# Four recurrent layers on one core: order of the first steps, of the doubling of the rotations and of the weight splits changed

## The edit

- Step 0, ScalarE: the SiLU that makes `y` of unit 0 is issued ahead of the two copies of the late rows out of PSUM. TensorE does its transposes between the two halves of the late projection, not behind all of it.
- Step 0 centres W2 chunks 0 and 1 only (`center_weights`), step 1 chunks 2 and 3; their moves by ScalarE follow. Fewer filler matmuls (`keep_clock`): none in steps 1 and 2, three instead of four in steps 4 and 6.
- The rotations of layers 1 to 3 from 32 to 64, and those of layer 1 from 64 to 128, are doubled by GpSimd in step 0. VectorE does the rest: layer 1 from 128 to 256 in step 0, layer 2 in step 2 and layer 3 in step 4 from 64 to 256; none in step 1.
- `HIGHS` gets a fourth place (`late`: behind `y` in even steps, ahead of the scaling of the other unit). In even steps the opening pieces stand between the two variances, and there are 0, 1, 1 of them in steps 2, 4, 6 (before 1, 2, 2, behind both variances), with one in the late place. In odd steps 3, 5, 7 the opening pieces are two instead of one.

```diff
--- before.py
+++ after.py
@@ -909,7 +909,9 @@
         m_done = sem(ctx, "m_done")
         s_made = sem(ctx, "s_made")
         load_in = [sem(ctx, f"load_in{r}") for r in range(LOAD_RING)]
+        rot_steps = sem(ctx, "rot_steps")
         rot_dve_steps = sem(ctx, "rot_dve_steps")
+        late_rotations = sem(ctx, "late_rotations")
         eps_made = sem(ctx, "eps_made")
         hi_made = sem(ctx, "hi_made")
         lo_made = sem(ctx, "lo_made")
@@ -979,15 +981,15 @@
         PIECES = LOADS * SPLITS
 
 
-        HIGHS = {0: (0, 0, 3), 1: (0, 1, 2), 2: (1, 1, 0), 3: (1, 1, 2), 4: (2, 1, 0), 5: (1, 1, 2), 6: (2, 1, 0), 7: (1, 1, 0)}
+        HIGHS = {0: (0, 0, 0, 3), 1: (0, 0, 1, 2), 2: (0, 1, 1, 0), 3: (2, 0, 1, 1), 4: (1, 1, 1, 0), 5: (2, 0, 1, 0), 6: (1, 1, 1, 0),
+                 7: (2, 0, 1, 0)}
         POOL_LOWS = {1: (0, 1, 2), 2: (3, 4, 5), 3: (6, 7, 8), 4: (9, 10, 11), 5: (12, 13, 14, 15), 6: (16, 17, 18),
                      7: (19, 20, 21), 8: (23,)}
         DVE_LOWS = {7: 22}
         assert sum(sum(k) for k in HIGHS.values()) == PIECES
         assert sorted([n for k in POOL_LOWS.values() for n in k] + list(DVE_LOWS.values())) == list(range(PIECES))
 
-        ROTATIONS = {0: [(l, SEQ // 8, SEQ // 4) for l in range(EARLY_LAYERS, DEPTH)],
-                     1: [(1, SEQ // 4, SEQ)], 2: [(2, SEQ // 4, SEQ)], 4: [(3, SEQ // 4, SEQ)]}
+        ROTATIONS = {0: 1, 2: 2, 4: 3}
 
         def pool_lows(n):
 
@@ -1083,6 +1085,14 @@
                     biased_row(TILES - 1)
 
             pool.memset(eps_part[:], (EPS / DIM) ** 0.5).then_inc(eps_made, 1)
+            count = [0]
+
+            def step(*several):
+                for ins in several:
+                    count[0] += 1
+                    ins.then_inc(rot_steps, 1)
+                pool.wait_ge(rot_steps, count[0])
+
             for i in range(UNITS):
                 one, two = halves(i)
                 if first_leads(i):
@@ -1092,7 +1102,10 @@
                 if not first_leads(i):
                     row_rstd(0, one)
                 if i == 0:
+                    double(pool, step, rot, rotation_products, slice(EARLY_LAYERS, DEPTH), SEQ // 8, SEQ // 4)
                     late_row_rstd()
+                    double(pool, step, rot, rotation_products, slice(EARLY_LAYERS, EARLY_LAYERS + 1), SEQ // 4, SEQ // 2)
+                    pool.sem_inc(late_rotations, 1)
                 for n in POOL_LOWS.get(i, ()):
                     split_low(n)
                 if i >= UNITS - HALVES:
@@ -1319,8 +1332,9 @@
                 for part, conv in enumerate((conv_re[:], conv_im[:])):
                     dve.wait_ge(gain_made, 2 * one + part + 1)
                     dve.tensor_tensor(conv, gain[:, part], rot[:, part, l], ALU.mult).then_inc(conv_made, 1)
-                for layer, have, want in ROTATIONS.get(i, []):
-                    double_one(dve, step, rot, late_pair, layer, have, want)
+                if i in ROTATIONS:
+                    dve.wait_ge(late_rotations, 1)
+                    double_one(dve, step, rot, late_pair, ROTATIONS[i], SEQ // (4 if i else 2), SEQ)
                 if i == 3:
                     bias_level()
                 if i in DVE_LOWS:
@@ -1441,46 +1455,53 @@
             act.wait_ge(eps_made, 1)
             for i in range(UNITS):
                 one, two = halves(i)
-                opening, between, closing = HIGHS[i]
+                l = one // BATCH
+                opening, late, between, closing = HIGHS[i]
+
+                def first_silu():
+                    act.wait_ge(turned[0], one + 1)
+                    if one > 0:
+                        act.wait_ge(turned_y_made, one)
+                    act.activation(y, t_ps(0, one), ACT.Silu, bias=vec[:, l, LN1_B:LN1_B + 1],
+                                   scale=vec[:, l, LN1_W:LN1_W + 1]).then_inc(y_made, 1)
+
                 if first_leads(i):
                     variance(0, one)
-                if two is not None:
+                    for _ in range(opening):
+                        next_high()
+                    if two is not None:
+                        variance(1, two)
+                    if i == 2:
+                        move_weights(4)
+                    first_silu()
+                    if i == 0:
+                        for h in range(HALVES):
+                            act.wait_ge(late_counted, h + 1)
+                            act.activation(row[:, TILE_OF[LATE_TOKENS], half(h)], late_rows_ps[h], ACT.Copy).then_inc(late_rows_moved, 1)
+                        for k in range(2):
+                            move_weights(k)
+                    for _ in range(late):
+                        next_high()
+                    if two is not None:
+                        scaled_second(two)
+                        for _ in range(between):
+                            next_high()
+                        hidden_silu(two)
+                else:
                     variance(1, two)
-                if i == 1:
-                    move_weights(3)
-                if not first_leads(i):
+                    if i == 1:
+                        move_weights(2)
                     for _ in range(opening):
                         next_high()
                     variance(0, one)
-                if i == 0:
-                    for h in range(HALVES):
-                        act.wait_ge(late_counted, h + 1)
-                        act.activation(row[:, TILE_OF[LATE_TOKENS], half(h)], late_rows_ps[h], ACT.Copy).then_inc(late_rows_moved, 1)
-                if i == 2:
-                    move_weights(4)
-                if first_leads(i):
-                    for _ in range(opening):
-                        next_high()
-                else:
+                    if i == 1:
+                        move_weights(3)
                     scaled_second(two)
                     for _ in range(between):
                         next_high()
                     hidden_silu(two, [0])
-                l = one // BATCH
-                act.wait_ge(turned[0], one + 1)
-                if one > 0:
-                    act.wait_ge(turned_y_made, one)
-                act.activation(y, t_ps(0, one), ACT.Silu, bias=vec[:, l, LN1_B:LN1_B + 1],
-                               scale=vec[:, l, LN1_W:LN1_W + 1]).then_inc(y_made, 1)
-                if first_leads(i) and two is not None:
-                    scaled_second(two)
-                    for _ in range(between):
-                        next_high()
-                if i == 0:
-                    for k in range(3):
-                        move_weights(k)
-                if two is not None:
-                    hidden_silu(two, range(0 if first_leads(i) else 1, FC))
+                    first_silu()
+                    hidden_silu(two, range(1, FC))
                 for _ in range(closing):
                     next_high()
 
@@ -1583,11 +1604,12 @@
                         mm = pe.transpose(late_rows_ps[h][:, c * P:(c + 1) * P], late_kT[:, h * per + c], ident[:])
                     mm.then_inc(late_rows_turned, 1)
 
-            def late_project():
-
-                for c in range(KC):
+            def late_project(chunks):
+
+                for c in chunks:
                     mm = pe.matmul(late_proj_ps, late_kT[:, c], winc[:, c], start=(c == 0), stop=(c == KC - 1))
-                mm.then_inc(late_projected, 1)
+                if chunks[-1] == KC - 1:
+                    mm.then_inc(late_projected, 1)
 
             def wide(dst, x_hi_c, x_lo_c, at, start, stop, hs=range(HALVES), x_lo_at=None):
 
@@ -1691,26 +1713,33 @@
                 if i == 0:
                     first_of(0)
                     late_turn()
-                    late_project()
-                if i == 1:
-                    center_weights(3)
-                    pe.wait_ge(weights_made, 3)
-                    keep_clock(3, 6)
-                if i == 2:
-                    keep_clock(2, 6)
-                    center_weights(4)
-                if first_leads(i):
-                    if i > 2:
-                        keep_clock(4, 6)
+                    late_project(range(KC // 2))
+                    turn_normal(0, one)
+                    late_project(range(KC // 2, KC))
+                    state_before_mix(one)
+                    for k in range(2):
+                        center_weights(k)
+                    pe.wait_ge(late_items_made, 1)
+                    first_of(1)
+                    center_mix(one)
+                elif first_leads(i):
+                    if i == 2:
+                        center_weights(4)
+                    else:
+                        keep_clock(3, 6)
                     turn_normal(0, one)
                     state_before_mix(one)
-                    if two is not None:
-                        turn_normal(1, two)
-                        state_before_back(two)
-                        if i == 2:
```

(21 more changed lines are left out.)

## What the kernel has to compute

```python
h = tok(x)                                  # (16, 128, 1024), a state-space kernel
h = concatenate([h, txt], axis=1)           # (16, 256, 1024): 256 tokens of 1024
# attention stand-in, 4 layers of width 128:
g = layernorm(h) @ Win.T + bin              # 1024 -> 128
for l in range(4):
    y = silu(layernorm(g) * l1w + l1b)
    y = sconv(y, p, lc)                     # a scan over the tokens with a complex rate p = |p| * rotation
    g = g + y * scl
    y = layernorm(g) * l2w + l2b
    g = g + silu(y @ W1.T + b1) @ W2.T + b2 # 128 -> 512 -> 128
h = h + layernorm(g) @ Wout.T + bout        # 128 -> 1024
h = h + experts(layernorm(h))               # base 1024x1024 plus low rank of 2 of 8 experts
```

## The kernel as it stood

| | |
|---|---|
| time, median of 3 | 213.24 us (213.19 to 213.71) |
| the profiled execution | 213.3 us, its span 211.5 us (slowest core) |
| first instruction of the layers | 68.9 us into the span |
| last stage begins | about 134 us |
| PE / DVE / ACT / POOL busy | 84% / 68% / 56% / 56% of the span |
| granted TensorE clock, cores 0 to 7 | 0.976 to 0.984 |

### Its profile

The page is one execution under the profiler, slowest core; times in us unless marked ns, Lnnn a source line. Parts: engine busy times, 40 slices in busy tenths (PEclk is TensorE's granted clock), DMA queues, the critical chain, the costliest instruction groups (busy, mean ns, idle before and its releaser), DMA issues.

```text
span 211.5 us, 3480 instructions; the slowest of 8 cores (210.9 to 211.5 us)
## 1 busy us (share of the span) xinstructions
PE 178.1 (84%) x1124; PEld 154.8 (73%) x1124; DVE 144.3 (68%) x352; ACT 118.4 (56%) x302; POOL 118.8 (56%) x181
## 2 busy tenths in 40 slices
PE   0046597999995987898999899999999999999993
PEld 0035496898995886776777678798788888888882
DVE  0899999898994697986896647576846625824402
ACT  2899977969854487788779786562340040021000
POOL 3775999999987118447558869271490500410400
PEclk9999579999999999999999999999999999999998
DMA  4796000000000891098430000000002002002002
GB/s 85 185 318 226 2 2 3 0 0 3 0 0 0 214 272 29 13 272 229 139 112 28 2 0 5 2 0 3 0 0 99 3 0 99 0 2 94 9 0 99
DMA packets 4386, 13.46 MB, mean 64 GB/s; under 512 B 912, under 2 KB 1296, under 8 KB 4112
## 3 DMA queue, kind: packets, MB, share of 16 engines
q1 hardware_dynamic: 4368, 13.24, 21.3%
HBM read 11.14 MB, written 2.10 MB: 63 GB/s over the span
## 4 chain that ended last, share of the span: by engine, by line
PE 46%; DVE 6%; POOL 6%; issue 4%; ACT 4%; DVEq 0%; POOLq 0%; ACTq 0%
PE banks L1599 27%; PE banks L1559 5%; PE banks L1571 4%; POOL wf L1048 3%; PE banks L1642 2%; POOL l_rstd L1043 2%; PE banks L1527 2%; PE banks L1626 2%; ACT squares L1360 1%; PE banks L1537 1%; PE banks L1510 1%; POOL row L1056 1%; ACT y2l L1387 1%; PE banks L1640 1%; DVE banks L118 1%
## 5 line engine op out<-in xcount | busy, mean ns | idle before, releaser
L1599 PE MATMUL banks<-wf,x_hi 128*128 128x512 f32 x128 | 36.4, 400 | 0.0
L740 PE MATMUL k_ps<-xs,ys 128*128 128x128 f32 (+1 forms) x256 | 31.2, 282 | 3.3 <-POOL ys L386 2.4
L740 PEld LDWEIGHTS k_ps<-xs,ys 128*128 128x128 f32 x256 | 30.5, 199 | 4.1 <-issue 4.0
L1073 POOL TENSOR_TENSOR row<-row,kT 128x1024 f32<-128x1024 f32 x4 | 9.6, 2410 | 37.6 <-DVE conv_im L1201 37.6
L1599 PEld LDWEIGHTS banks<-wf,x_hi 128*128 128x128 f32 x128 | 23.3, 189 | 5.1
L1043 POOL TENSOR_TENSOR l_rstd<-var,minus_half 128x2 f32<-128x2 f32 x18 | 12.7, 706 | 21.4 <-ACT squares L1360 21.4
L1048 POOL TENSOR_TENSOR wf<-wf_raw,wf 128x472 fp32r<-128x472 f32 x18 | 20.9, 1191 | 0.0
L1599 PE MATMUL banks<-wf,x_lo 128*128 128x512 f32 x64 | 20.8, 396 | 0.0
L1559 PE MATMUL banks<-y2l,w 128*128 128x256 f32 x64 | 16.4, 390 | 1.7 <-ACT y2l L1387 1.4
L1360 ACT ACTIVATE squares<-banks,eps_part 128x128 f32<-128x128 f32 x36 | 12.9, 363 | 8.0 <-PE banks L1571 3.8
L386 POOL TENSOR_TENSOR ys<-w_im,n 128x512 f32<-128x512 f32 x16 | 17.0, 1068 | 0.4
(11 more groups left out here) (223 smaller groups left out, 432.1 us busy)
## 6 DMA issues: line engine op xcount, KB each, us to landing
wf_raw<-in_experts SPq DMA_DIRECT2D x6, 708.0 KB, 8.0
out<-row SPq DMA_DIRECT2D x8, 256.0 KB, 2.5
w_raw<-in_experts SPq DMA_DIRECT2D x2, 708.0 KB, 5.3
row<-in_txt SPq DMA_DIRECT2D x2, 512.0 KB, 6.6
w<-in_w_t SPq DMA_DIRECT2D x1, 1024.0 KB, 10.8
w_raw<-in_w_n SPq DMA_DIRECT2D x1, 1024.0 KB, 12.5
kT<-in_row_bias SPq DMA_DIRECT2D x2, 512.0 KB, 10.6
win_sb<-in_win_n SPq DMA_DIRECT2D x1, 512.0 KB, 4.4
```

Source lines behind the costliest of these rows:

```text
L740: mm = pe.matmul(to, y[:, r, part, h:h + 2].rearrange("p h b c -> p (h b c)"), x[:, r, h:h + heads].rearrange("p h b a -> p (h b a)"), sta ...
L1599: mm = pe.matmul(dst[:, half(h)], x, w, start=(start and k == 0), stop=(stop and k == 2))
```

## Forecast, written ahead of the run

No engine full, layers bound by a chain from TensorE through ScalarE, GpSimd, VectorE and back. Terms -0.5 - 0.35 + 0.3 + 0.05 = -0.5 us, leaning a little beyond: 212.6 us from 213.24, between 211.7 and 213.5.

## On the chip

Faster: a run takes 1.0% less time than it did.

The changed kernel takes 211.34 us (median of 4 runs, 211.26 to 211.49) where the kernel before took 213.31 us (213.19 to 213.71, 4 runs). The ratio is 0.9897, with a 95% interval of 0.9874 to 0.9921: 1.97 us less, and three times the 0.64 us that was forecast. The profiled execution of the slowest core has a span of 209.5 us, before 211.5 us. In some executions, of whatever kernel, the cores of one die show a lower granted clock and the time is some per cent longer; times and ratios here are of the executions without that.

A forecast was written before the change was run, and what follows sets the result against it.

The forecast's parts named there:

- Step 0: ScalarE's row copies leave the way of y; first squares of step 1 at 77.9 instead of 78.50; 0.5 us gained.
- Step 1: Doublings leave VectorE: up to 1.0 us, of which 0.35 kept, since ScalarE has move, y and late high part in a row.
- Steps 3, 5 and 7: A second opening high part of 0.52 us between two variances, where 0.49 us were idle; about 0.1 us lost each, 0.3 in all.
- The even steps: The opening part fills a similar gap, and shorter fillers give back nothing waited for; 0 to 0.1 us lost.
- The way to the other side: First weights' load late for ScalarE's high parts, no gain in step 0; 0.25 us lost in six steps; 214.0 us; slower 0.14.
- The last stage: The stage behind 134 us should keep its length and start earlier or later with the layers.

## Looking back

### Why the direction was right and the size wrong

The main cause of the gain: the first squares of step 1 come 0.96 us earlier, because the SiLU that makes y goes ahead of the row copies and the third centring of W2 is out of step 0. The normalisation behind those squares comes another 0.28 us earlier, since it no longer stands behind doublings on VectorE. And without doublings in step 1 the passage from step 1 to step 2 takes 0.66 us less. That is 1.90 of the 1.94 us by which the layers became shorter (62.93 to 60.99 us); the rest of the kernel kept its length.

The forecast was 212.6 us, in a range of 211.7 to 213.5 us; 211.34 us were measured. What failed is the price of ScalarE's queue: the forecast charged moves and high parts there at places where nothing waited for them. Its sum was 0.5 + 0.35 us gained in steps 0 and 1, less 0.35 us lost behind them, and it leaned 0.14 us beyond that. Measured were 1.24 and 0.66 us gained and nothing lost. All terms missed on the same side: 0.74, 0.31 and 0.35 us, 1.40 us together.

**Step 0: right in kind, mis-sized, and one cost wrong (0.5 us forecast, 1.24 measured).** The forecast said that y leaves its wait behind the row copies, that the first squares of step 1 then come at 77.9 us instead of 78.50, and that two moves of 0.60 us behind them, where there was one, fill most of the 0.64 us that ScalarE idled ahead of the scaling of the feed-forward half.

Two paths lead to the squares: y, scan and centring of the mix; and TensorE's centring of W2, ScalarE's moves and its three high parts. Before, the first ended last, and ScalarE waited 0.26 us for it. With y put back behind the copies the squares came 7.07 us after the first normalisation, with ScalarE idle for 1.22 us; with the third centring and its move put back in step 0 they came after 7.06 us, right behind the high parts; in the kernel before after 7.07; only with both parts changed after 6.11. Neither part is worth anything without the other. That both single cases agree with the kernel before to 0.01 us is chance: the early y also puts off the centring of W2, so that the first move starts 3.26 us after the first normalisation, before 2.90. And the third centring costs 0.95 us because it takes TensorE that long: before, the second and third move start 0.95 us apart (75.24 and 76.19), with ScalarE idle for 0.35 us between them.

The size failed at two terms. The squares were forecast at 77.9 and came, on the same clock, at 77.55. Of these 0.35 us, 0.10 can be placed: the three high parts are 1.56 us long together, but the squares start 1.46 us after the first of them (76.30 to 77.76), since an instruction starts before the one ahead of it has ended. The rest lies ahead of the high parts, where the forecast gives no times, and stays open. The Trainium skill, "Perfetto Trace Analysis", section "Optimizing Scalar/DVE Operations", says that an instruction's profiled latency holds its access overhead about twice, as the write-acknowledgement half overlaps with the next instruction. This trace agrees that they overlap, here by 0.12 us of a move's 0.60 (78.44 to 78.92).

From the squares to the scaling 2.9 us were counted where 2.57 passed, and here the cost was wrong: the second move cost nothing. The scaling waits for root, normalisation and transposes, not for ScalarE's moves. It starts at 80.33, 0.96 us after its normalisation (before 0.94), and about 0.2 us after the last move, of 79.61, would have let it start (an estimate from the 0.48 to 0.50 us between starts in this trace). With one move there, in the kernel before with the doublings alone changed, 2.58 us passed. What shortened the way from 2.83 us is that the normalisation no longer stands 0.30 us behind a root that is ready, and to that the forecast, which named the fewer doublings, gave no price. These two terms are 0.35 + 0.33 = 0.68 of the missing 0.74 us.

The doublings moved alone gave 0.27 us in step 0. With everything else changed and the doublings back on VectorE, nothing was lost there (7.71 against 7.72 us), so in the changed kernel the early y would have taken that wait away as well.

**Step 1: right in kind, mis-sized (0.35 us forecast, 0.66 measured).** The forecast saw up to 1.0 us of VectorE's doublings behind a reciprocal root that was already there, and kept a third of it, since move, y and a late high part stand in a row on ScalarE. The row costs nothing: its members start at 87.27, 87.77 and 88.22, and the scaling at 88.95, 0.96 us behind the normalisation that it needs, where it was 0.95 before. Nor could the whole 1.0 us come: it is the wait of the mixing half's normalisation. That of the feed-forward half, up to which the stretch runs, had waited 0.70 us (root at 88.96, start at 89.66). That wait is what went; with the doublings put back 0.67 us of it returned (9.29 against 8.62).

It was nearly not so. With the fillers of step 2 back, the move starts later and the scaling follows the normalisation after 1.15 us: 0.19 us lost. In the kernel with the doublings alone changed, which had these fillers and a high part ahead of y, 0.42 us of the gain was given back at that place. Dropping the fillers of step 2, which the forecast held for worthless, is worth 0.19 us. Those of step 1 were not tried by themselves.

**Steps 3, 5 and 7: wrong (0.3 us loss forecast, none measured).** The forecast let a second high part of 0.52 us not quite fit in 0.49 us of idle time, and charged 0.1 us for each of three steps. In the trace after, the two high parts in step 7 start at 122.96, the next squares at 124.05, with no idle time and no delay: the step takes as long as before. With all high parts back in their old places every stretch was the same within 0.02 us. The even steps, for which 0 to 0.1 us was forecast, lost nothing either.

**The way to the other side**, that the first weights' load isn't there yet when ScalarE comes to its high parts earlier than 76.68, came about only in part. On core 0 ScalarE took them at 76.30, on the clock of before 0.6 us earlier than 76.68, right behind its move. On core 4 they started 0.70 us after the move instead of 0.50, at 76.24, which fits the load: it was issued at 68.85, and the shortest of the three took 7.4 us to land. This core is the one whose layers took 61.19 us. The moved high parts, to which that way gave 0.25 us in each step, cost nothing.

**The last stage** kept its length, as forecast: from the last normalisation of the layers to the last multiplication by VectorE it took 73.69 us before (134.34 to 208.03) and 73.68 after (132.64 to 206.32).

### What to carry to other kernels

Charge an added instruction only where something waits for its engine's queue. Here the forecast charged the moves behind the first squares, the row of move, y and high part, and the second high parts of steps 3, 5 and 7, and none of them delayed what came behind, since that waited for another engine anyhow. Where the queue does count, add the distances of the starts, not the lengths: moves 0.60 us long let the next instruction start after 0.48 to 0.50 us.

Where two paths into one wait end within some tenths of each other (here 0.26 us), neither shows its worth alone: look at what the other path would do at the earlier time. Two changes that are worth nothing singly can be worth 0.96 us together. And cut the layers at a repeated instruction when the trace has one: the stretches mostly repeated to some hundredths of a microsecond where whole times scatter by some tenths.

### What the runs showed of the hardware

In the kernel with the third centring back in step 0, a gap of 1.86 us in TensorE's work, in a stretch of small matmuls, was followed on seven of the eight cores by a granted clock of 0.50, the lower of the two levels (1.2 GHz of 2.4), from 81 to 83 us on, for some 3 us. On core 2 of the same execution the same gap was not followed by a fall, nor were the gaps of 0.70 to 0.92 us in the changed kernel and of 0.83 us in the one before, at the same place, on any core. The fall cost 1.66 us in one step, and with it a kernel whose squares came 0.95 us later had layers that were 2.6 us longer. The Trainium skill, "TensorE: Matmul & The Clock Gate", section "What's actually happening", names 1.2 GHz as the idle level and 2.4 GHz as the busy one; the trace agrees, with 0.50 behind that gap and 1.00 elsewhere in these steps.

So the second centring that the change put in step 1 did two things: it took 0.95 us out of step 0, and, by TensorE's time line, it stood where the removed fillers had stood. That it is this which holds the clock there is argued from the gaps, not shown: the run that took it away also made the squares and the next transposes later, and so the gap longer, and core 2 kept its clock all the same.
